# Moving operands of the matmuls 128, 256 and 64 bytes past a multiple of 512

**Profile.** How to read it: one execution, slowest core, us unless ns; L and a number is a source line. 1 busy time by engine, 2 the same in 40 slices (tenths; PEclk the granted TensorE clock), 3 DMA queues, 4 the chain that set the end, 5 groups by cost and what they waited for, 6 DMA issues and landing times.

```text
span 719.5 us, 9909 instructions
## 1 busy us (share of the span) xinstructions
PE 708.8 (99%) x3176; PEld 588.3 (82%) x3176; DVE 532.2 (74%) x895; ACT 241.0 (33%) x403; POOL 24.2 (3%) x38
## 2 busy tenths in 40 slices
PE   9999999999999999999999999999999999999995
PEld 8788888888888888888888888888888888888884
DVE  6898677776768768677786777767686786777666
ACT  3542323423233332323333233233333324234230
POOL 4000000000000000000000000000000000000000
PEclk9999999999999999999999999999999999999998
DMA  8935416253251634406254161532516344060502
GB/s 256 185 88 112 122 25 138 73 121 113 57 118 58 138 96 94 114 31 147 80 117 117 36 134 63 128 106 70 108 55 144 90 106 125 22 141 15 118 1 60
DMA packets 115135, 70.49 MB, mean 98 GB/s; under 512 B 7344, under 2 KB 106160, under 8 KB 115120
## 3 DMA queue, kind: packets, MB, share of 16 engines
q1 hardware_dynamic: 112432, 68.20, 39.4%
q10 hardware_dynamic: 2528, 2.10, 0.9%
q0 software_dynamic: 160, 0.01, 0.0%
HBM read 37.77 MB, written 16.78 MB: 76 GB/s over the span
## 4 chain that ended last, share of the span: by engine, by line
PE 95%; DVE 1%; issue 0%; DVEq 0%
PE pj L787 95%; DVE stats L453 0%; DVE h L582 0%; DVE yT L661 0%; PE tp L787 0%; DVE yT L650 0%; DVE wz_lo L514 0%; DVE y L665 0%; DVE mean_rstd L463 0%; PE tp L843 0%; DVE var_eps L465 0%; DVEq L175 0%; DVE y L653 0%; DVEq L664 0%
## 5 line engine op out<-in xcount | busy, mean ns | idle before, releaser
L569 DVE SCALAR_TENSOR_TENSOR zh<-pj,bias,z 128x512 f32<-128x512 f32 x64 | 48.1, 751 | 104.9 <-PE pj L787 95.5
L393 ACT ACTIVATE z<-pj,bias 128x512 f32<-128x512 f32 x64 | 44.0, 688 | 236.3 <-PE pj L787 236.3
L787 PE MATMUL pj<-xT_hi,wz_hi 128*128 128x512 f32 (+1 forms) x260 | 100.6, 387 | 0.3 <-DVE wz_lo L514 0.3
L787 PE MATMUL pj<-xT_hi,wz_lo 128*128 128x512 f32 (+1 forms) x260 | 100.3, 386 | 0.0
L787 PE MATMUL pj<-xT_lo,wz_hi 128*128 128x512 f32 (+1 forms) x260 | 100.3, 386 | 0.0
L787 PE MATMUL pj<-xT_hi,wh_hi 128*128 128x512 f32 (+1 forms) x260 | 100.3, 386 | 0.0
L787 PE MATMUL pj<-xT_hi,wh_lo 128*128 128x512 f32 (+1 forms) x260 | 100.3, 386 | 0.0
L787 PE MATMUL pj<-xT_lo,wh_hi 128*128 128x512 f32 (+1 forms) x260 | 100.3, 386 | 0.0
L787 PE MATMUL pj<-h_hi,wg_hi 128*128 128x512 f32 x256 | 99.7, 389 | 0.0
L787 PE MATMUL pj<-h_hi,wg_lo 128*128 128x512 f32 x256 | 99.6, 389 | 0.0
L787 PE MATMUL pj<-h_lo,wg_hi 128*128 128x512 f32 x256 | 99.6, 389 | 0.0
(11 more groups left out here) (94 smaller groups left out, 1118.8 us busy)
## 6 DMA issues: line engine op xcount, KB each, us to landing
x_q<-in_L_attn_x_dram SPq DMA_DIRECT2D x64, 256.0 KB, 5.2
x_tok<-in_L_attn_x_dram SPq DMA_DIRECT2D x15, 1024.0 KB, 5.3
xn_q<-x_tok SPq DMA_DIRECT2D x240, 64.0 KB, 2.1
out_dram<-y SPq DMA_DIRECT2D x60, 256.0 KB, 4.2
gate<-in_L_attn_W_g_dram SPq DMA_DIRECT2D x4, 256.0 KB, 8.5
x_tok<-in_L_attn_x_dram SPq DMA_DIRECT2D x2, 256.0 KB, 4.0
x_tok<-in_L_attn_x_dram ACTq DMA_DIRECT2D x2, 256.0 KB, 4.4
hid<-in_L_ffn_Ws_dram SPq DMA_DIRECT2D x4, 128.0 KB, 6.0
```

Of the source, the lines that this page charges most:

```text
L393: act.activation(z[:, c % 2, :], u[:, :], ACT.Sigmoid, bias=bias[:, c:c + 1]).then_inc(z_a_ready, 1)
L569: dve.scalar_tensor_tensor(zh[:, c % 2, :], pj_bank(Z_H + 2 * c + 1)[:, :], bias[:, K + c:K + c + 1], z[:, c % 2, :], ALU.add, ALU.mult).t ...
L787: mm = pe.matmul(dst, st, mv, start=(i == 0 and j == 0), stop=end)
```

**Starting point.**

| | before |
|---|---|
| median of 3 executions | 721.12 us (721.12 to 721.15) |
| profiled execution: time / span | 721.33 us / 719.5 us |
| TensorE busy | 708.8 us, 99% of the span |
| weight loads busy | 588.3 us, 82% |
| VectorE busy | 532.2 us, 74% |
| ScalarE busy | 241.0 us, 33% |
| mean granted TensorE clock | 0.996 |

**Reference program.**

```python
xn = _layernorm(x)                                   # x: 8192 tokens x 512
z  = sigmoid(xn @ W_z + b_z)                         # fast and slow halves, 256 features each
h  = parallel_scan(1 - z, z * (xn @ W_h + b_h))      # along the tokens
attn = sigmoid(h @ W_g + b_g) * h
ffn  = square(relu(xn @ Ws1)) @ Ws2                  # 512 -> 256 -> 512
# routed experts: prob = trunc(softmax of the two best logits); zero unless one of them is exactly 1
out = x + attn + ffn + routed
```

**Modification.** Three filler tensors are allocated between the weights and the moving operands. The weights keep their addresses. The two parts of `xT` start 128 bytes past a multiple of 512, those of `h` 256 bytes, those of `hidT` 64 bytes. All that is allocated later (staging of the weights, `x_tok`, `x_q`, `xn_q`, the float32 `h`, `z`, `gate`, `y` and so on) is shifted too. No instruction is added, removed or reordered.

```diff
         w1_hi, w1_lo = sb("w1_hi", [P, K, F], F32R), sb("w1_lo", [P, K, F], F32R)
         w2_hi, w2_lo = sb("w2_hi", [P, KF, D], F32R), sb("w2_lo", [P, KF, D], F32R)
+        step_x = sb("step_x", [P, 128 // 4])
         xT_hi, xT_lo = sb("xT_hi", [P, K, TOK], F32R), sb("xT_lo", [P, K, TOK], F32R)
+        step_h = sb("step_h", [P, 128 // 4])
         h_hi, h_lo = sb("h_hi", [P, K, TOK], F32R), sb("h_lo", [P, K, TOK], F32R)
+        step_hid = sb("step_hid", [P, (512 + 64 - 256) // 4])
         hidT_hi, hidT_lo = sb("hidT_hi", [P, KF, TOK], F32R), sb("hidT_lo", [P, KF, TOK], F32R)
```

**After the run.** Change in run time: +1.9%.

The changed kernel takes 735.25 us (median of 4 executions, 734.99 to 735.37) against 721.13 us before in the same runs: 1.0194 times as long, 95% interval 1.0182 to 1.0206. That is 14.1 us more.

The account below looks back on a forecast made before the run. The prediction took TensorE's unbroken matmuls to bound the kernel, 226.7 ns from start to start. It summed 0 us for the loop and some tenths at the ends to 721.1 us, no change, range 713 to 735.

Parts of the forecast that it names:

- what bounds the kernel: Long middle of the run: TensorE bounds, 244 matmuls unbroken in 55.31 us, 226.7 ns apart; VectorE, 224.31 of 300 us, hidden.
- a shifted start costs the loop nothing: Matmul loop: moving operands off a 512-byte multiple still stream at 0.417 ns a column, so 0 us; within 0.2%: chance 0.52.
- the 13.3 ns beyond the columns: Every matmul: about 13.3 ns whatever its length, put down to the change of weights; about 41 us at stake were it addresses.
- the way to a slower kernel: Each matmul off the multiple pays part of a fetch, 16 columns or 6.7 ns: 20.5 us, about 741.6 us; slower: chance 0.30.
- the way to a faster kernel: Half of each matmul's 13.3 ns is weights and moving operands clashing at equal residues: about 701 us; faster: chance 0.18.

**Why the prediction was wrong.**

The main cause: TensorE's pace depends on the distance, in bytes within a partition and less all multiples of 512, between the start of the weights and the start of the moving operand. In a steady stream of one distance, a matmul of 512 columns follows the last one after 226.7 ns at 0 or 256, after 228.9 at 64, after 232.4 at 128. The change made the kernel 14.1 us longer. By the starts of one tile, 10.9 us of that come from x, 120 of the 192 matmuls of a tile, which got a distance of 128, and 3.2 us from the FFN's inner product at 64 and the h matmuls between its stretches. The proof is a pair of runs: with the weights moved by 128 bytes together with everything else the kernel took 721.20 us, and with the weights alone moved by 128 it took 738.14 us.

- **Right: what bounds the kernel.** The matmuls follow one another without a wait, before and after; in the window from 300 to 600 us TensorE is busy for all 300 us in both. VectorE, ScalarE and the DMAs stayed hidden, and the places of their buffers are not the cause: with x alone at a distance of 128 and their buffers on multiples of 512, the kernel still took 733.58 us.
- **Wrong, the step that failed: that a shifted start costs the loop nothing.** The prediction expected "the moving stream to run at the same 0.417 ns a column from a start off a 512-byte multiple, because its words stay aligned". It put 0 us on the loop; the loop took 14.2 us more by the starts of one tile (0.89 us a tile, 16 tiles). Word alignment says that an operand is read rightly, not how fast. The Trainium skill draws this line too: "SBUF — State Buffer", section "Operand start alignment", says of the multiple of the element size that "This is about legality, not speed". The runs agree: distances of 64, 128 and 256 all are multiples of 4 bytes, and their paces differ by up to 5.7 ns.
- **Wrong: the 13.3 ns beyond the columns taken for a constant that has nothing to do with addresses.** Beyond 512 columns at 0.417 ns, 213.3 ns, a matmul took about 13.3 ns at a distance of 0 or 256, 15.6 at 64 and 19.1 at 128. The three operands had it in equal amount while they all stood at the same distance from their weights. Whether the 13.3 ns themselves belong to the change of weights, as the prediction held, no run shows, as every matmul brought new weights. The comparison of x, h and the inner product in the kernel before could not tell the two apart.
- **Half right: the way to a slower kernel.** It named the right direction, 741.6 us, by 6.7 ns on every matmul for a start off the multiple. The measured price is 4.6 ns in the mean (14.1 us / 3,072), it differs by distance (2.2 ns at 64, 5.7 at 128, nothing at 256), and it is not the moving operand's own place: with weights and moving operands all at 128 there was none (721.20 us).
- **Wrong way round: the way to a faster kernel.** It supposed that equal places make weights and moving operand clash. For matmuls of 512 columns, equal places or a distance of 256 were the fastest of those measured, at 226.7 ns.

Within the 14.2 us, x holds 0.68 us x 16 = 10.9 us. The rest, 0.20 us x 16 = 3.2 us, is in the inner product at 64 and the h matmuls between its stretches. Those h matmuls stood at 256, which is free when all moving operands stand there (721.22 us), yet took 230.8 ns in the mean. With x put back on the multiple they still took 230.8, so the neighbours at 64 slow them down. In that kernel x, now at a distance of 0, came after the inner product too: its first ten starts took 232 ns each and the other 110 took 226.6.

Not settled is what in TensorE makes the distance count. While one matmul streams, the next weights are loaded: in the kernel before, a matmul on h and the load of the weights for the next one, 0.19 us long, both start at 302.18 us. So both are read at once, and a dependence on their distance points at those two reads; no run separated them. The Trainium skill, "TensorE: Matmul & The Clock Gate", section "Step-by-step: what each phase is for", has two independent read ports for them, so that loading weights takes no read bandwidth from the running matmul. By that rule alone one would expect the distance not to matter; here it cost up to 5.7 ns a matmul, and the measurement decides.

**What to carry to other kernels.**

Where matmuls of 512 float32r columns follow each other without a gap and each brings new weights, as here, the places of weights and moving operands belong together: keep their starts at a distance of 0 or 256 bytes beyond a multiple of 512, and let a filler tensor see to it, because any small tensor allocated between them can move one against the other. A common shift of both costs nothing (721.20 us). To see it in a profile, don't read the length of one matmul, which went from 0.39 us to 0.39 or 0.40, but count the matmuls in an unbroken piece of the chain: 244 against 239.

**What had not been expected.**

- The pace has a memory. 12 matmuls at a free distance were still at 230.8 ns in the mean after a stretch at 64, and where a longer stretch at a free distance came after one at 64, the first ten starts took 232 ns each and the others 226.6.
- One distance can have two rhythms. x at a distance of 128 settled at 232.3 ns in the changed kernel and at 233.3 ns when it alone was shifted, with starts of 229 and 238 ns in turn; all its own addresses relative to the weights were the same. The two kernels differ in the distances of h and the inner product, whose matmuls come before x, and in the places of the later buffers; which of these picks the rhythm no run shows.
- Matmuls of 256 columns did not lose at a distance of 128. With the weights alone shifted, the first tile's timeline reads as follows; from the first row to the second there are 45 starts of 256 columns, 5.34 us / 45 = 118.7 ns each:

```profile
13.06 0.28 PE L788 MATMUL pj<-xT_hi,wz_hi 128*128 128x256 f32 x1
...
18.40 0.40 PE L788 MATMUL pj<-xT_hi,wz_hi 128*128 128x512 f32 x1
```

  The same 45 starts in the kernel before take 5.40 us / 45 = 120.0 ns each:

```profile
13.14 0.28 PE L787 MATMUL pj<-xT_hi,wz_hi 128*128 128x256 f32 x1
...
18.54 0.40 PE L787 MATMUL pj<-xT_hi,wz_hi 128*128 128x512 f32 x1
```

  So the prices above are those of matmuls of 512 columns; the 256-column matmuls of this kernel did not pay the one at 128.
